# Products with v in groups of two key tiles, in every second step

## The chip, the cores and the metric

One core of one Trainium2 chip. The metric is the device time of one execution in microseconds (us), of inputs in device memory to the output there.

## The reference

Two attention blocks over x of 4 batches x 512 tokens x 256 features, conditioned on a vector `emb` per batch. Layer 0 has 8 heads and linear attention (softmax of q over features, of k over tokens, `att = k^T v`, `y = q att`). Layer 1 has 16 heads of 16 features and ordinary softmax attention; the change lies in it. Cut to what matters:

```
xn = layer_norm(x); q, k, v = xn @ q_w + q_b, xn @ k_w + k_b, xn @ v_w + v_b     # (B, 512, 16, 16)
att = einsum('bnhl,bmhl->bnmh', q, k) + (1 - mask) * -1e6
att = softmax(att, axis=m)
y = einsum('bnmh,bmhl->bnhl', att, v)
h = layer_norm(y) * (1 + scale) + shift
x = x + silu(h) @ out_w + out_b
```

## The kernel before, in words

Everything is written out by hand, engine by engine, with semaphores; each engine takes its instructions in the order of the program. Layer 0 runs first (some 150 us) and isn't touched in its order.

Layer 1 works one batch per turn (`turn(pre, att_b, post)`): the attention of batch `att_b`, and beside it the projections of the next batch `pre` and the output of the batch before, `post`. The turns are `turn(0, None, None)`, `turn(1, 0, None)`, `turn(2, 1, 0)`, `turn(3, 2, 1)`, `turn(None, 3, 2)` and `last_post`; below, the four with an attention are called the first to the last attention turn. A turn has 16 steps s, step s = 4 g + m: g is a group of four heads (of G = 4), m a tile of 128 keys (of NT = 4). Each step has four inner steps hh (of HG = 4). In each of them TensorE makes a pair:

- `scores` (L1311): k tile x all 512 queries, one head, into one of three PSUM banks. ScalarE takes the exponential of it (L653) into `probs`. Product u waits for the exponential of u - 3.
- `maximum` (L1282): the scores of a head in the other orientation, 6 steps ahead of use, into one of two PSUM banks. VectorE takes the row maximum (L963). Product i waits for the maximum of i - 2. After 16 of them the maxima are split (`split_max`), turned by TensorE (`turn_max`, L1295, at hh = 1 of steps 2, 6, 10, 14), copied (L661) and sent by DMA into `q_stack` for the scores of the next four heads, from which they are then taken off inside the product.

At hh = 1 of step s stands `weigh(s - 1)` (L1327): four products v x probabilities (float32, two instructions each), one for each head, into four strips of 32 partitions of one PSUM bank (`OUTPUT`), summed over the four key tiles. After the fourth, ScalarE copies the bank (`take_o`, L682, at steps 4, 8, 12 and 0), and TensorE turns it (`turn_o`, L1341, at steps 5, 9, 13 and 1) for the division on VectorE (`normalise`, L982 and L983). `probs` holds the tiles of two steps.

Between the inner steps stands side work, through one PSUM bank (`SIDE`): `side(s, 0)` at hh = 2 and `side(s, 1)` at hh = 0 of the next step. Steps 1, 2: transposes of the next batch's normalised x. Steps 3, 4, 7, 8: its q and k (L1137). Steps 11, 12: its v (L1151). Steps 5, 6: transposes for the batch before; 9, 10: its output projection (L1151). ScalarE reads the side bank at hh = 0 of the step behind (`read_side`), and there also makes the tanh (step 7) and the splitting casts to bfloat16 (L568 at steps 5 and 9, L572 at steps 7 and 11). VectorE takes statistics of `pre` in step 0 and of `post` in step 3, and normalises in steps 1 and 4; the reciprocal root between is on GpSimd (L469).

The functions that the diff touches, and those that call them:

Of the kernel before, what the change touches and what calls it, by code (L numbers as in the profile page):

```python
# [10 lines left out]
P = 128  # L11
B, T, D, TE = 4, 512, 256, 512
NT = T // P
KT = D // P
# [8 lines left out]
R_MAX = R_MASK + 3  # L23
K_MAX = R_MAX
K_EXP = R_MAX + 2
PROBS = 2

PLACES_Q = (slice(0, 3), slice(3, 5), slice(5, 6))
PLACES_K = (slice(1, 6, 2), slice(2, 5, 2), slice(0, 1))
# [31 lines left out]
def build(nc, a, out):  # L61
    with ExitStack() as ctx:
        def sb(name, shape, dt=F32):
            return ctx.enter_context(nc.sbuf_tensor(name, shape, dt))
# [18 lines left out]
        w_v1 = sb("w_v1", [P, KT, D])  # L83
        probs = sb("probs", [P, PROBS, HG, T])
        cols = sb("cols", [P, N_COLS])
# [59 lines left out]
        in_probs = lambda at, n: probs_room[:, at * T:(at + n) * T]  # L145
        qv = in_probs(0, 4).rearrange("p (n d) -> p n d", d=2 * D)
        k_exp = in_probs(4, KT).rearrange("p (f t) -> p f t", t=T)
        q_exp = in_probs(6, 2).rearrange("p (n d) -> p n d", d=D)
        q_t = sb("q_t", [P, KT, T])
        k_tok = sb("k_tok", [P, NT, D])  # L150
        mask0_wide = sb("mask0_wide", [P, T])
        att = sb("att", [P, KT, P])
        k_negmax = sb("k_negmax", [P, KT])
        k_sum = sb("k_sum", [P, KT])
# [92 lines left out]
        STEPS = G * NT  # L247
# [23 lines left out]
        def first(b):  # L271
            return isinstance(b, int) and b == 0
# [31 lines left out]
        def rows_turned_at(pre, att_b, s):  # L304

            if att_b is None:
                return (pre if s == FIRST_MAXIMA + HG else None, 0)
            if s % NT != 2:
                return (None, 0)
            return (att_b, s // NT + 1) if s // NT + 1 < G else (pre, 0)  # L310
# [224 lines left out]
        def _(act):  # L535
# [109 lines left out]
            def exponential(b, s, hh):  # L645
                u = HG * s + hh
                act.wait_ge(s_ps.sem, s_ps.at(b, u + 1))

                if s >= PROBS:
                    act.wait_ge(probs_used.sem, probs_used.at(b, s - PROBS + 1))  # L650
                elif not first(b):
                    act.wait_ge(probs_used.sem, probs_used.at(b - 1, STEPS + s - PROBS + 1))
                nc.scalar.activation(probs[:, s % PROBS, hh, :], ps[:, SCORES + u % 3, :], ACT.Exp  # L653
                                     ).then_inc(probs_ready.sem, 1)
# [20 lines left out]
            def take_o(b, g):  # L675
                act.wait_ge(probs_used.sem, probs_used.at(b, NT * (g + 1)))

                if g >= 2:
                    act.wait_ge(o_tp_ps.sem, o_tp_ps.at(b, g - 1))
                elif not first(b):  # L680
                    act.wait_ge(o_tp_ps.sem, o_tp_ps.at(b - 1, G + g - 1))
                nc.scalar.copy(o_sb[:, g % 2, :], ps[:, OUTPUT, :]).then_inc(o_copied.sem, 1)  # L682

            def read_side(pre, post, s):

                if post is not None and s in XN_POST:
                    modulate(1, post, XN_POST.index(s), SIDE)
                    if s == XN_POST[-1]:
                        tanh(1, post)
                if pre is not None:  # L690
                    what, k = piece(pre, s)
                    if what == "xn":
                        take_xn_t(1, pre, k, SIDE)
                    if what == "qk":
                        take_qk(pre, k // 2, k % 2, SIDE)
                        if k % 2 == 1:
                            first_part(pre, k // 2)
                    seconds = FIRST_SECOND_PART if first(pre) else SECOND_PART
                    if s in seconds:
                        second_part(pre, seconds[s])  # L700

            def turn(pre, att_b, post, beside=lambda s: None):
                for s in range(STEPS):
                    beside(s)
                    for hh in range(HG):
                        if att_b is not None:
                            exponential(att_b, s, hh)
                        if hh == 0:
                            read_side(pre, post, s - 1)
                        if hh == 1 and att_b is not None and s in (4, 8, 12):  # L710
                            take_o(att_b, s // NT - 1)
                        if hh == 2 and post is not None and s == 0:
                            take_o(post, G - 1)
                        row_b, row_g = rows_turned_at(pre, att_b, s)
                        if hh == 2 and row_b is not None:
                            take_max_row(row_b, row_g)
                        if hh == 2 and pre is not None and s >= STEPS - 2:
                            mask_v(pre, s - (STEPS - 2))
                        if hh == 3 and att_b is not None and s <= 1:
                            mask_v(att_b, 2 + s)  # L720
# [360 lines left out]
        def _(pe):  # L1081
# [232 lines left out]
            def weigh(b, s):  # L1314

                g, m = divmod(s, NT)
                if g == 0:
                    pe.wait_ge(v1_ready.sem, v1_ready.at(b, m + 1))
                if m == 0:

                    if g >= 1:
                        pe.wait_ge(o_copied.sem, o_copied.at(b, g))
                    elif not first(b):
                        pe.wait_ge(o_copied.sem, o_copied.at(b - 1, G))
                for hh in range(HG):
                    pe.wait_ge(probs_ready.sem, probs_ready.at(b, HG * s + hh + 1))
                    last = mm(ps[32 * hh:32 * hh + 32, OUTPUT, :], v1[:, m, g * HG + hh, :], probs[:, s % PROBS, hh, :],  # L1327
                              start=(m == 0), stop=(m == NT - 1))
                last.then_inc(probs_used.sem, 1)
# [67 lines left out]
            def turn(pre, att_b, post, beside=lambda s: None):  # L1397
                for s in range(STEPS):
                    beside(s)
                    b, g, m = maxima_at(pre, att_b, s)  # L1400
                    for hh in range(HG):
                        if att_b is not None:
                            scores(att_b, s, hh)
                        if b is not None:
                            maximum(b, g, m, hh)
                            if att_b is None:
                                keep_warm(1, 2)
                            elif first(att_b) and s < 2:

                                keep_warm(1, TURNED)  # L1410
                        if hh == 0:
                            side(pre, post, s - 1, 1)
                            if att_b is not None and s in (5, 9, 13):
                                turn_o(att_b, s // NT - 1)
                            if post is not None and s == 1:
                                turn_o(post, G - 1)
                        if hh == 1:

                            if att_b is not None and s >= 1:
                                weigh(att_b, s - 1)  # L1420
                            if post is not None and s == 0:
                                weigh(post, STEPS - 1)
                        if hh == 1:
                            row_b, row_g = rows_turned_at(pre, att_b, s)
                            if row_b is not None:
                                turn_max(row_b, row_g)
                        if hh == 2:
                            side(pre, post, s, 0)

            def last_post():  # L1430
                b = B - 1
                weigh(b, STEPS - 1)
                turn_o(b, G - 1)
                keep_warm(WARM_LAST_NORM, OUTPUT)
                for j in range(2):
                    for f in range(KT):
                        for n in (2 * j, 2 * j + 1):
                            pe.wait_ge(tail["xn"], n + 1)
                            last = nc.tensor.transpose(ps[:, KT * j + f, (n % 2) * P:(n % 2 + 1) * P],
                                                       xn[1][:, n, f * P:(f + 1) * P], ident)  # L1440
                        last.then_inc(tail["tp"], 1)
                keep_warm(WARM_LAST_TANH, OUTPUT)
                for j in range(2):
                    pe.wait_ge(tail["silu"], j + 1)
                    for n in (2 * j, 2 * j + 1):
                        last = tokens(ps[:, OUT_BANKS[j], (n % 2) * D:(n % 2 + 1) * D], tanh_h, w_out[1], n, D)
                    last.then_inc(tail["out"], 1)
# [43 lines left out]
```

## Time and profile before

| | |
|---|---|
| median of 3 runs | 2117.03 us (435.0, 2117.05, 2117.03) |
| the profiled execution, its own time | 432.13 us |
| its span | 430.3 us |
| TensorE granted clock, mean | 0.988 |
| busy share: TensorE, VectorE, ScalarE, GpSimd | 91%, 75%, 57%, 21% |

The span is from the first to the last instruction of the profiled execution. A busy share is the time in which an engine has an instruction under way; ends of matrix products are modelled, and one product overlaps the next. Times in the rows are us from the start of the span; in brackets stands for how long an engine was idle before, and what ended it.

### The profile page before, as it was taken

To read this page: it belongs to the slowest core of one execution; us is meant where nothing else is said; L and a number is where in the kernel's file an instruction comes from. 1 tells how busy PE (TensorE), PEld (TensorE's weight loads), DVE (VectorE), ACT (ScalarE), POOL (GpSimd) and SP (SyncE) were. 2 spreads that over 40 slices of the span, in tenths; PEclk is the share of its full clock that TensorE was granted. 3 is DMA by queue.
4 is the path that set the end of the run, shared out by engine and by line. 5 is a ranking of instruction groups with operands and counts; after the bars stand their busy time and mean duration, and the time that the engine had idled before them with its cause. 6 is when DMAs were issued, how large, how long until landed. Compare 5 with 4: busy or idle time off the path is not lost.

```text
span 430.3 us, 6494 instructions
## 1 busy us (share of the span) xinstructions
PE 393.4 (91%) x1944; PEld 180.1 (42%) x1944; DVE 323.3 (75%) x694; ACT 245.7 (57%) x431; POOL 89.9 (21%) x82
## 2 busy tenths in 40 slices
PE   6988989899958999999989999988999998899996
PEld 2465564744725223334323434523334532233334
DVE  3888979897377896767888877789878786978123
ACT  1242635415522157776667887577797667667742
POOL 2963031230351010252011242101134100100010
PEclk9989999999999999999999999999999999989999
DMA  7930001000464020257220235620036622000101
GB/s 232 373 108 2 24 0 24 2 1 0 157 190 157 15 75 2 75 163 209 75 75 2 76 126 171 196 76 0 0 118 195 187 65 76 1 2 1 51 0 49
DMA packets 25768, 36.08 MB, mean 84 GB/s; under 512 B 2120, under 2 KB 21000, under 8 KB 25744
## 3 DMA queue, kind: packets, MB, share of 16 engines
q1 hardware_dynamic: 25744, 35.79, 26.9%
q8 instruction: 12, 0.20, 0.2%
q14 instruction: 12, 0.10, 0.1%
HBM read 20.96 MB, written 14.69 MB: 83 GB/s over the span
## 4 chain that ended last, share of the span: by engine, by line
PE 62%; DVE 21%; ACT 6%; issue 6%; POOL 3%; DMA 1%; DVEq 0%; ACTq 0%; SPq 0%; POOLq 0%
PE ps L1327 13%; PE ps L1151 11%; PE ps L1311 10%; PE ps L1282 10%; DVE row_max L963 8%; PE ps L1137 4%; PE ps L1122 3%; PE ps L1145 2%; DVE stats L775 2%; PE ps L1197 2%; ACT probs L653 2%; POOL rstd L469 2%; PE ps L1341 2%; DVE xn_in L798 2%; DVE xn_mid L798 1%
## 5 line engine op out<-in xcount | busy, mean ns | idle before, releaser
L963 DVE TENSOR_REDUCE row_max<-ps 128x1 f32<-128x512 f32 x256 | 167.6, 686 | 45.1 <-PE ps L1282 44.4
L653 ACT ACTIVATE probs<-ps 128x512 f32<-128x512 f32 x256 | 142.2, 594 | 63.0 <-PE ps L1311 62.2
L1282 PE MATMUL ps<-k_stack,q_stack 99*128 99x512 bf16 x256 | 98.3, 384 | 7.7 <-DVE row_max L963 5.8
L1311 PE MATMUL ps<-q_stack,k_stack 101*128 101x512 bf16 x256 | 96.5, 383 | 5.0 <-ACT probs L653 5.0
L1327 PE MATMUL ps<-probs,v 128*32 128x512 f32 x512 | 70.9, 611 | 0.0
L1311 PEld LDWEIGHTS ps<-q_stack,k_stack 101*128 101x128 bf16 x256 | 24.6, 98 | 67.0 <-ACT probs L653 34.5
L1282 PEld LDWEIGHTS ps<-k_stack,q_stack 99*128 99x128 bf16 x256 | 25.0, 98 | 55.5 <-DVE row_max L963 38.0
L467 POOL TENSOR_TENSOR var_eps<-mean_var,eps_col 128x4 f32<-128x4 f32 x15 | 3.0, 199 | 175.7 <-DVE mean_var L782 175.7
L1151 PE MATMUL ps<-w_out,tanh_h 128*128 128x256 f32 x128 | 30.6, 380 | 0.2
L481 POOL TENSOR_TENSOR qk_rest<-qk,qk_part 128x1024 f32<-128x1024 f32 x8 | 17.1, 2134 | 57.2 <-ACT qk_part L568 57.2
L1151 PE MATMUL ps<-w_qv,xn_t 128*128 128x512 f32 x64 | 28.8, 592 | 0.0
L1087 PE MATMUL ps<-zeros 128*128 128x512 bf16 x88 | 27.1, 404 | 1.2 <-DVE zeros L744 1.2
L1151 PEld LDWEIGHTS ps<-w_out,tanh_h 128*128 128x128 f32 x128 | 24.1, 190 | 6.7 <-DVE tanh_h L808 1.8
L484 POOL TENSOR_TENSOR qk_part<-qk_rest,qk_part 128x1024 bf16<-128x1024 f32 x8 | 17.0, 2128 | 41.4 <-ACT qk_part L572 41.4
L543 ACT ACTIVATE xn_t<-ps,cols 128x512 f32<-128x512 f32 x16 | 11.9, 771 | 19.5 <-PE ps L1122 19.0
L1327 PEld LDWEIGHTS ps<-probs,v 128*32 128x32 f32 x512 | 11.2, 108 | 22.9 <-issue 18.8
L560 ACT ACTIVATE qk<-ps,cols 128x512 f32<-128x512 f32 x16 | 11.0, 688 | 16.8 <-PE ps L1137 16.8
L579 ACT ACTIVATE probs<-probs,k_negmax 128x512 f32<-128x512 f32 x8 | 5.8, 722 | 24.8 <-DVE k_negmax L841 24.8
L475 POOL TENSOR_TENSOR x<-x,vec 128x1024 f32<-128x1024 f32 (+1 forms) x8 | 18.9, 2362 | 0.0
L661 ACT COPY max_row<-ps 8x512 bf16<-8x512 bf16 x16 | 8.9, 559 | 16.0 <-PE ps L1295 16.0
L1151 PEld LDWEIGHTS ps<-w_qv,xn_t 128*128 128x128 f32 x64 | 11.9, 190 | 13.9 <-issue 13.9
L1151 PE MATMUL ps<-w_v,xn_t 128*128 128x256 f32 x64 | 16.9, 387 | 0.8 <-ACT qk L560 0.8
(113 smaller groups left out, 502.3 us busy)
## 6 DMA issues: line engine op xcount, KB each, us to landing
scratch<-qk_part SPq DMA_DIRECT2D x16, 384.0 KB, 2.9
q_stack<-scratch SPq DMA_DIRECT2D x16, 384.0 KB
k_stack<-scratch SPq DMA_DIRECT2D x16, 384.0 KB
scratch<-qk_part SPq DMA_DIRECT2D x16, 256.0 KB, 2.5
scratch<-qk_part SPq DMA_DIRECT2D x16, 128.0 KB, 1.8
x<-in_x SPq DMA_DIRECT2D x1, 1536.0 KB, 13.2
out<-x SPq DMA_DIRECT2D x3, 512.0 KB, 3.6
mask_wide<-in_mask_BxSx_fk SPq DMA_DIRECT2D x4, 256.0 KB, 3.1
```

The costliest lines, as they stand in the source:

```text
L475: nc.gpsimd.tensor_tensor(tokens_of(b), tokens_of(b), bias_out[:, layer:layer + 1, :].to_broadcast([P, NT, D]), ALU.add).then_inc(plus_rea ...
L481: nc.gpsimd.tensor_tensor(qk_rest[:, f, :, :], qk[:, f, :, :], qk_part[:, 0, f, :, :], ALU.subtract).then_inc(rest_ready.sem, 1)
L484: nc.gpsimd.tensor_tensor(qk_part[:, 2, f, :, :], qk_rest[:, f, :, :], qk_part[:, 1, f, :, :], ALU.subtract).then_inc(part2_ready.sem, 1)
L653: nc.scalar.activation(probs[:, s % PROBS, hh, :], ps[:, SCORES + u % 3, :], ACT.Exp).then_inc(probs_ready.sem, 1)
L963: nc.vector.tensor_reduce(row_max[:, g, n, m:m + 1], ps[:, MAXIMA + i % 2, :], AX.X, ALU.max).then_inc(a_read.sem, 1)
L1087: mm(ps[:, bank, :], zeros[:, 0:P], zeros[:, :], start=True, stop=True)
L1122: last = nc.tensor.transpose(ps[:, bank, n * P:(n + 1) * P], xn[i % 2][:, n, f * P:(f + 1) * P], ident)
L1137: last = mm(ps[:, bank, :], wt[:, half, o * P:(o + 1) * P], xn_t[1][:, half, :], start=(half == 0), stop=(half == KT - 1))
L1151: last = mm(out_cols, left[:, f, n * P:(n + 1) * P], wt[:, f, 0:width], start=(f == 0), stop=(f == KT - 1))
L1282: mm(ps[:, MAXIMA + i % 2, :], q_stack[0:K_MAX, h, n * P:(n + 1) * P], k_stack[0:K_MAX, h, :], start=True, stop=True).then_inc(a_ps.sem, 1)
L1311: mm(ps[:, SCORES + u % 3, :], k_stack[0:K_EXP, g * HG + hh, m * P:(m + 1) * P], q_stack[0:K_EXP, g * HG + hh, :], start=True, stop=True). ...
L1327: last = mm(ps[32 * hh:32 * hh + 32, OUTPUT, :], v1[:, m, g * HG + hh, :], probs[:, s % PROBS, hh, :], start=(m == 0), stop=(m == NT - 1))
```

## The change

`weigh` is called in even steps only, twice: in step s for the key tiles of steps s - 2 and s - 1 (and at step 0 of the next turn for 14 and 15). `probs` holds four steps' tiles for this. In even steps the first half of the side work goes from hh = 2 to hh = 3, and `take_o` goes from hh = 1 to hh = 2. Three tensors of layer 0 now share the room of `probs`.

```diff
--- before.py
+++ after.py
@@ -23,7 +23,7 @@
 R_MAX = R_MASK + 3
 K_MAX = R_MAX
 K_EXP = R_MAX + 2
-PROBS = 2
+PROBS = 4
 
 PLACES_Q = (slice(0, 3), slice(3, 5), slice(5, 6))
 PLACES_K = (slice(1, 6, 2), slice(2, 5, 2), slice(0, 1))
@@ -146,9 +146,9 @@
         qv = in_probs(0, 4).rearrange("p (n d) -> p n d", d=2 * D)
         k_exp = in_probs(4, KT).rearrange("p (f t) -> p f t", t=T)
         q_exp = in_probs(6, 2).rearrange("p (n d) -> p n d", d=D)
-        q_t = sb("q_t", [P, KT, T])
-        k_tok = sb("k_tok", [P, NT, D])
-        mask0_wide = sb("mask0_wide", [P, T])
+        q_t = in_probs(8, KT).rearrange("p (f t) -> p f t", t=T)
+        k_tok = in_probs(10, 2).rearrange("p (n d) -> p n d", d=D)
+        mask0_wide = in_probs(12, 1)
         att = sb("att", [P, KT, P])
         k_negmax = sb("k_negmax", [P, KT])
         k_sum = sb("k_sum", [P, KT])
@@ -707,7 +707,7 @@
                             exponential(att_b, s, hh)
                         if hh == 0:
                             read_side(pre, post, s - 1)
-                        if hh == 1 and att_b is not None and s in (4, 8, 12):
+                        if hh == 2 and att_b is not None and s in (4, 8, 12):
                             take_o(att_b, s // NT - 1)
                         if hh == 2 and post is not None and s == 0:
                             take_o(post, G - 1)
@@ -1414,21 +1414,24 @@
                                 turn_o(att_b, s // NT - 1)
                             if post is not None and s == 1:
                                 turn_o(post, G - 1)
-                        if hh == 1:
-
-                            if att_b is not None and s >= 1:
+                        if hh == 1 and s % 2 == 0:
+
+                            if att_b is not None and s >= 2:
+                                weigh(att_b, s - 2)
                                 weigh(att_b, s - 1)
                             if post is not None and s == 0:
+                                weigh(post, STEPS - 2)
                                 weigh(post, STEPS - 1)
                         if hh == 1:
                             row_b, row_g = rows_turned_at(pre, att_b, s)
                             if row_b is not None:
                                 turn_max(row_b, row_g)
-                        if hh == 2:
+                        if hh == (3 if s % 2 == 0 else 2):
                             side(pre, post, s, 0)
 
             def last_post():
                 b = B - 1
+                weigh(b, STEPS - 2)
                 weigh(b, STEPS - 1)
                 turn_o(b, G - 1)
                 keep_warm(WARM_LAST_NORM, OUTPUT)
```

## Rows read from the trace of the kernel before

**Rows 1.** Windows, one per attention turn: length, then busy us (instructions) by engine.
```profile
156.56:222.05 65.49, 62.62 (x332) 23.36 (x331) 49.31 (x98) 46.69 (x85) 12.21 (x8) 1.00 0.33 98
...
222.05:291.94 69.89, 66.24 (x353) 27.30 (x352) 57.08 (x119) 50.20 (x90) 13.41 (x10) 1.00 0.33 100
...
361.82:415.10 53.28, 49.78 (x269) 17.05 (x268) 31.68 (x70) 37.32 (x71) 1.22 (x2) 0.97 0.03 11
```

**Rows 2.** The group of row maxima on VectorE, over the whole span.
```profile
L963 DVE TENSOR_REDUCE row_max<-ps 128x1 f32<-128x512 f32 x256 | 167.6, 686 | 45.1 <-PE ps L1282 44.4
```

**Rows 3.** Timeline, steps 13 and 14 of the first attention turn, all engines.
```profile
206.59 0.60 PE L1341 MATMUL ps<-consts,o_sb 128*128 128x128 f32 x4
...
207.56 1.06 PE L1327 MATMUL ps<-probs,v 128*32 128x512 f32 x8
...
208.27 0.25 DVE L982 RECIPROCAL o_rec<-ps 128x16 f32<-128x16 f32 x1
...
208.55 0.39 PE L1311 MATMUL ps<-q_stack,k_stack 101*128 101x512 bf16 x1
...
208.55 0.42 DVE L983 TENSOR_TENSOR y<-ps,o_rec 128x256 f32<-128x256 f32 x1
...
208.78 0.38 PE L1282 MATMUL ps<-k_stack,q_stack 99*128 99x512 bf16 x1
...
209.20 1.29 DVE L963 TENSOR_REDUCE row_max<-ps 128x1 f32<-128x512 f32 x2 [0.22 <-PE ps L1282]
...
210.03 0.38 PE L1282 MATMUL ps<-k_stack,q_stack 99*128 99x512 bf16 x1 [0.22 <-DVE row_max L963]
...
210.54 0.39 PE L1282 MATMUL ps<-k_stack,q_stack 99*128 99x512 bf16 x1
...
210.86 1.06 PE L1327 MATMUL ps<-probs,v 128*32 128x512 f32 x8
```

**Rows 4.** Timeline, TensorE, second attention turn: v products at even steps (without step 10).
```profile
218.40 1.07 PE L1327 MATMUL ps<-probs,v 128*32 128x512 f32 x8
...
227.30 1.06 PE L1327 MATMUL ps<-probs,v 128*32 128x512 f32 x8
...
235.47 1.06 PE L1327 MATMUL ps<-probs,v 128*32 128x512 f32 x8
...
244.23 1.07 PE L1327 MATMUL ps<-probs,v 128*32 128x512 f32 x8
...
253.02 1.06 PE L1327 MATMUL ps<-probs,v 128*32 128x512 f32 x8
...
272.44 1.06 PE L1327 MATMUL ps<-probs,v 128*32 128x512 f32 x8
...
280.76 1.06 PE L1327 MATMUL ps<-probs,v 128*32 128x512 f32 x8
...
288.29 1.07 PE L1327 MATMUL ps<-probs,v 128*32 128x512 f32 x8
```

**Rows 5.** Timeline, steps 7 and 8 of that turn, ScalarE and TensorE.
```profile
247.78 0.76 ACT L549 ACTIVATE half_h<-ps,film_now 128x512 f32<-128x512 f32 x1
...
249.25 1.02 PE L1137 MATMUL ps<-xn_t,w_q 128*128 128x512 f32 x2
...
249.53 1.03 ACT L572 CAST qk_part<-qk_rest 128x1024 bf16<-128x1024 f32 x1
...
250.47 2.05 ACT L653 ACTIVATE probs<-ps 128x512 f32<-128x512 f32 x4
...
251.20 0.38 PE L1311 MATMUL ps<-q_stack,k_stack 101*128 101x512 bf16 x1 [0.50 <-ACT probs L653]
```

**Rows 6.** Timeline, step 1 of that turn, GpSimd and TensorE.
```profile
222.82 1.02 POOL L469 TENSOR_TENSOR rstd<-var_eps,minus_half 128x4 f32<-128x4 f32 x1
...
224.41 0.66 PE L1130 MATMUL ps<-consts,xn_in 128*128 128x128 f32 x2 [0.76 <-DVE xn_in L798]
```

**Rows 7.** Timeline, TensorE in step 5 of the last turn.
```profile
378.19 1.87 PE L1327 MATMUL ps<-probs,v 128*32 128x512 f32 x8
```

## The prediction, made before the change was built

> **What bounds the kernel now.** I read first the windows, one per attention turn, then the timeline of single steps, and last the waits inside them. The four turns take 65.49, 69.89, 69.88 (the third repeats the second) and 53.28 us, 258.5 of the 430.3 us span; the change leaves the rest alone. In the second turn TensorE is busy 66.24 of 69.89 us, VectorE 57.08 and ScalarE 50.20 [rows 1]. That looks like a kernel bound by TensorE, but the timeline says more. One turn is 16 steps; a step has four pairs (one product for the scores, one for the maxima), one group of products with v, and in steps 1 to 12 side work. TensorE takes everything in program order, so two small stores decide whether it may go on: the maxima have two PSUM banks and the scores three. A maximum pair i can't be issued before VectorE has read pair i-2.
>
> The rows of a step without side work show this [rows 3]. Products of a pair start 0.23 us apart (208.55, 208.78), so a pair is 0.44 us. VectorE starts on a maximum 0.42 us after its product (209.20), and keeps at it 0.69 us alone [rows 2] or 0.6 us from start to start in a run (1.29 for two). The third maximum product waits until 210.03, which is 0.83 us after VectorE began the first. So a run of pairs goes at VectorE's 0.6 us and not at TensorE's 0.44: three or more pairs in a row cost TensorE some 0.2 us each, unless other TensorE work stands between them. The group with v is such other work: it takes TensorE from 207.56 to 208.55, 0.99 us, in which VectorE catches up.
>
> **What the change does to TensorE alone.** A group with v holds 8 instructions that run in four column strips at once, two passes deep. Its row is 1.06 us long; the tail by which a lone row overlaps its follower is 0.39 - 0.23 = 0.16 us, so its two passes stream for about 0.86 to 0.9 us [rows 3]. From the start of the group to the next score is 0.99, so 0.13 is lost at its end, and it begins 0.32 us after the last maximum product instead of 0.22 (210.54 to 210.86), so 0.10 is lost at its start. A second group directly behind the first pays neither: a pair of groups takes 0.10 + 0.99 + 0.86 = 1.95 us instead of 2 x 1.09 = 2.18. Saved: 0.23 us x 32 pairs = 7.4 us, if all of it lies on the path. The row says 0.23 us for going into the four-strip form and out of it. The Trainium skill (TensorEngine Tiling, Key Properties) has the reason: "Changing tiling mode (not just tile) drains the TensorE". By that rule alone the change gives the 7.4 us; the same page (PSUM Bottleneck) warns that with packed products the copy out of PSUM may become the bottleneck, which speaks against it.
>
> **What it moves.** In every even step TensorE is now away from the pairs for 1.85 us (0.99 + 0.86), in odd steps not at all. VectorE has at most two maxima in hand when the double group begins, 1.2 us of work, and gets the next one 1.85 + 0.22 + 0.42 = 2.5 us after its start: it stands still for up to 1.2 us every two steps, where before it was at most 1.6 - 1.2 = 0.4 us twice. And in the odd steps nothing covers VectorE's other work. So I go through the two-step cycles, from one double group to the next. Before, by the starts of the groups in even steps, they take 8.90 (0 to 2), 8.17, 8.76, 8.79, 19.42 for the two from 8 to 12, 8.32 and 7.53 us (14 to the next 0) [rows 4].
>
> Cycle 0 to 2. The transposes at step 1 wait for a chain: statistics on VectorE in step 0, the reciprocal root on GpSimd (1.02 us from 222.82), the normalisation on VectorE, then the transposes at 224.41 with TensorE idle for 0.76 us before [rows 6]. The group at step 1 ran inside this wait. The double group at step 0 comes ahead of the statistics and delays the whole chain by its second 0.86 us, and step 1 has nothing to fill the wait with (0.76 becomes about 1.8). Price +0.86.
>
> Cycle 6 to 8. In step 7 ScalarE does the modulation at 247.78, a tanh, and the second cast from 249.53 (1.03), and only then the exponentials, from 250.47. The score product at 251.20, first of step 8, needs the first of these, and TensorE idles 0.50 us for it, although step 7 had a group as a filler [rows 5]. The start of this ScalarE work follows the side work of step 7, which follows the double group of step 6: 0.86 us later. The filler is gone (the wait becomes 0.50 + 1.09 = 1.6). Price +0.86.
>
> Cycle 12 to 14, counted from the score product behind the double group. Maximum products at 0.22 and 0.66, half a side piece (1.02 - 0.16 = 0.86, [rows 5]) to 1.74, a pair with its maximum at 1.96, the second half to 3.04, the turning of the output (0.60 - 0.16 = 0.44, [rows 3]) to 3.48, the maximum of the second pair of step 13 at 3.70. VectorE starts on it at 4.12, then does the division of the output (0.7 us, from 208.27 to the end of the row at 208.55), and the next maxima from 5.4 and 6.05. The first maximum product of step 14 thus goes at 5.4 + 0.83 = 6.2 and the second at about 6.8, and the group at 7.1. Cycle: 1.85 + 7.1 = 8.95 against 8.32, +0.6. The three small operations on the maxima that follow (an estimate, 0.6 us) lie beside the double group.
>
> The other cycles, in the same way. 2 to 4 holds statistics behind each maximum of step 3: VectorE is not idle but late at the double group, TensorE waits twice, estimate +0.5. 4 to 6: four normalisations in step 4, the division and the split in step 5, a POOL chain in front, +0.7. 8 to 12: side halves of 0.86 stand between the pairs everywhere, nothing waits, and the saving comes through, with the wait behind one silu hidden: -0.6 for both. 14 to 0: the first score product of the next turn waits for the last exponential of this one whatever the order; the double group adds 0.86, and ScalarE loses an idle time of 0.5: +0.4. Sum for a turn: 0.86 + 0.5 + 0.7 + 0.86 - 0.6 + 0.6 + 0.4 = +3.3 us, twice +6.6.
>
> First turn: the same in 0 to 2 (+0.86) and at the end (+0.4); three cycles with a division as in 12 to 14 (+1.8), the others about +0.3: +3.4. Last turn: +2.0, of which 6 to 8 is near +1, and the six steps without maxima, where ScalarE is late and three banks don't carry it over 1.85 us, another +0.9; its step 5 ran on a slow clock and is in the balance below.
>
> Moved with it: the copy of the output on ScalarE goes behind one more exponential, whose score product follows the double group, so it waits for nothing that it did not wait for; the side work of even steps goes one pair later, behind which nobody is late. Nothing changes its order on the queues of SP and GpSimd. The row maxima of the next four heads, turned behind the double group of steps 2, 6, 10, have one group less between them and the scores that need them (step 4, 8, 12): 0 to 0.9 us each; I take 0, since six pairs of 0.6 us still stand between. Four tiles of probabilities are what the double group needs to be free of new waits; by themselves they get no gain here, since the exponentials [rows 5] are held by scores and not by used tiles. The tensors of layer 0 that now lie in the probabilities' room are read before the first exponential is written: 0. End: the last group but one runs while the last exponential is computed, 0 to -0.5 us, kept at 0.
>
> **Sum**: 3.4 + 6.6 + 2.0 = +12.0 us. The profiled execution took 432.13 us itself (span 430.3), so 444.1. The lowest of the runs shown, 435.0, lies 2.9 us above that; the other two lie 1682 us higher, which no part of the trace answers to, so I set the forecast against 435.0: 447 us, 2.8% slower. The chip tells about 2% from no change.
>
> **Rivals.**
> (a) TensorE's own time decides, and the banks absorb the rest: -7.4 us where every saving is on the path, 427.6 us (-1.7%). For it: TensorE is busy 66 of 70 us [rows 1]. Against it: the waits at 210.03 and 251.20. If half of the stalls come (19.4 us of stalls have to come for +12, the half is 9.7), the time is 435 - 7.4 + 9.7 = 437. This is the way to not slower; chance 0.34 for within 2%, and 0.06 for faster by over 2%, which needs over 8.7 us, more than the rows give, say through waits of ScalarE and VectorE that also go.
> (b) The double group starves VectorE and ScalarE: my forecast, +9 to +18; chance 0.48.
> (c) The same, and TensorE's clock falls in the longer waits. In step 5 of the last turn, behind waits, a group took 1.87 us instead of 1.06 [rows 7], and the clock of this turn is 0.97 against 1.00 [rows 1]. With the products around it one such fall costs about 1.3 us; cycles 0 to 2 and 6 to 8 have waits of 1.6 to 1.8 us in three or four turns each. Four falls: 447 + 5 = 452; chance 0.1. The Trainium skill (TensorE: Matmul & The Clock Gate, Part 1) has the two clock states that the row shows, and puts a fall down to idle stretches.
> (d) The change doesn't do what it says: the second group pays the 0.23 us too (its weights can't be loaded while the first streams). Then +12 + 7.4 = 454; chance 0.02.
>
> The point from which (b) decides over (a) is how often three or more pairs stand in a row behind VectorE work: in five of eight cycles by my count.
>
> **Range.** 434 to 457: from half of the stalls, less 3, to (c) and (d). Faster by over 2% 0.06, within 2% 0.34, slower by over 2% 0.60 (0.48 + 0.10 + 0.02).
>
> **What would show it.** The v row of 16 instructions is about 1.9 us long, and the next score starts 1.85 us behind its start. A maximum product in odd steps is preceded by waits for row_max, a score product at the start of step 8 by 1.6 us of waiting for probs, the transposes of step 1 by 1.8 us. Turns 2 and 3 take 73 us each. I am wrong if these turns are at or under 70 us, which means that VectorE's lateness at the double group is repaid inside it.

## The result, and the profile after

The changed kernel took 449.19 us in the median of four executions (444.92 to 449.82). Against the kernel before, on the same chip, the ratio is 1.032 [1.021, 1.043]: slower by 3.2%. Two of the four executions of the kernel before read 2117 us and are left out of every comparison; the other two are 433.87 and 435.0. The forecast was 447 us, 434 to 457.

First lines of the page of the kernel before, then of the changed one. VectorE and ScalarE have no more work than before. TensorE is busy for 8.1 us more (393.4 to 401.5) in a span that is 17.7 us longer: so part of the added time is waiting, and part is products that take longer, which the clock will explain.

```profile
span 430.3 us, 6494 instructions
...
PE 393.4 (91%) x1944; PEld 180.1 (42%) x1944; DVE 323.3 (75%) x694; ACT 245.7 (57%) x431; POOL 89.9 (21%) x82
```

```profile
span 448.0 us, 6492 instructions
...
PE 401.5 (90%) x1938; PEld 185.5 (41%) x1944; DVE 321.8 (72%) x694; ACT 243.1 (54%) x431; POOL 90.0 (20%) x82
```

Below, a "double group" is the two groups with v that now stand together in an even step. Windows of the changed kernel, cut where a middle turn and the last one begin with their double group (columns as in [rows 1]; the last but two is the granted clock). A middle turn takes 75.09 us for 69.89, at a clock of 0.95 for 1.00. The last window, 59.57 us, begins and ends at other groups than the one in [rows 1] and can't be compared with it.

```profile
222.68:297.77 75.09, 69.08 (x353) 28.82 (x352) 57.03 (x119) 49.54 (x90) 13.43 (x10) 0.95 0.30 93
373.03:432.60 59.57, 53.41 (x297) 18.82 (x296) 33.84 (x74) 38.90 (x75) 1.22 (x2) 0.96 0.04 12
```

Timeline of the changed kernel, TensorE, second attention turn: the double groups, answering to [rows 4].

```profile
222.68 2.93 PE L1327 MATMUL ps<-probs,v 128*32 128x512 f32 x16
...
225.54 0.39 PE L1311 MATMUL ps<-q_stack,k_stack 101*128 101x512 bf16 x1
...
242.93 1.92 PE L1327 MATMUL ps<-probs,v 128*32 128x512 f32 x16
...
251.85 1.92 PE L1327 MATMUL ps<-probs,v 128*32 128x512 f32 x16
...
280.52 1.92 PE L1327 MATMUL ps<-probs,v 128*32 128x512 f32 x16
...
289.39 1.92 PE L1327 MATMUL ps<-probs,v 128*32 128x512 f32 x16
```

Two things are to be seen. A double group is 1.92 us long, 0.86 more than a single one, so the saving inside it is there. And the one at 222.68 took 2.93: TensorE stood at 1.2 GHz there. The next score product started 2.86 us behind its start and not 1.85.

Steps 0 and 1 of that turn in the changed kernel, answering to [rows 6]: TensorE waits 0.77 us for a maximum bank and 0.93 us for the normalised x, with a little work between. Before, it waited 0.76 us for the normalised x there, and 0.56 us more for a later part of it at 226.61.

```profile
228.97 1.02 POOL L469 TENSOR_TENSOR rstd<-var_eps,minus_half 128x4 f32<-128x4 f32 x1
...
229.24 0.39 PE L1282 MATMUL ps<-k_stack,q_stack 99*128 99x512 bf16 x1 [0.77 <-DVE row_max L963]
...
230.56 0.65 PE L1130 MATMUL ps<-consts,xn_in 128*128 128x128 f32 x2 [0.93 <-DVE xn_in L798]
```

Steps 6 to 8 in the changed kernel, answering to [rows 5]. The modulation at 256.26 and the tanh hold ScalarE as before. The first score product of step 8 now waits 1.05 us instead of 0.50, and the side product at 257.07 already waits 0.18 us for its bank.

```profile
256.26 0.76 ACT L549 ACTIVATE half_h<-ps,film_now 128x512 f32<-128x512 f32 x1
...
257.07 1.13 PE L1137 MATMUL ps<-xn_t,w_q 128*128 128x512 f32 x2 [0.18 <-ACT half_h L549]
...
258.01 1.03 ACT L572 CAST qk_part<-qk_rest 128x1024 bf16<-128x1024 f32 x1
...
258.94 2.05 ACT L653 ACTIVATE probs<-ps 128x512 f32<-128x512 f32 x4
...
259.68 0.38 PE L1311 MATMUL ps<-q_stack,k_stack 101*128 101x512 bf16 x1 [1.05 <-ACT probs L653]
```

From the starts of the first score product of each step, in the second attention turn, come the lengths of the steps in us. The row "changed" is the changed kernel in its second profile (`e8_after_again`, below), the row "dummies" the one with dummy products (`e5_warm`).

| step | 0 | 1 | 2 | 3 | 4 | 5 | 6 | 7 | 8 | 9 | 10 | 11 | 12 | 13 | 14 | 15 |
|---|---|---|---|---|---|---|---|---|---|---|---|---|---|---|---|---|
| before | 2.85 | 5.06 | 4.27 | 4.04 | 4.56 | 4.75 | 3.57 | 4.67 | 4.56 | 5.49 | 4.78 | 4.58 | 4.57 | 4.15 | 3.51 | 4.48 |
| changed | 5.35 | 5.16 | 6.03 | 3.46 | 5.42 | 3.87 | 4.61 | 4.67 | 5.42 | 3.91 | 5.86 | 3.83 | 5.43 | 3.35 | 4.86 | 3.84 |
| dummies | 3.71 | 5.06 | 5.13 | 3.45 | 5.42 | 3.87 | 4.61 | 4.66 | 5.42 | 3.91 | 5.86 | 3.83 | 5.44 | 3.35 | 4.85 | 3.84 |

The change should cost 0.86 us in each even step and give back 1.09 in each odd one. With the dummies, which keep the clock up, steps 6, 10 and 14 cost more, 1.04, 1.08 and 1.34 us. Steps 1 and 7 give back nothing, and 3, 5, 11, 13 and 15 give back 0.59, 0.88, 0.75, 0.80 and 0.64; only step 9, with 1.58, gives back more than its group.

### The profile page after: what moved, and what is told of

Same layout as the page of the kernel before. It is cut to its first block, busy times and chain, and to the rows that moved or that the text cites. A ratio compares the mean times of both kernels' runs of the same rounds, so it can differ in the third digit from the quotient of the medians.

```text
span 448.0 us, 6492 instructions
## 1 busy us (share of the span) xinstructions
PE 401.5 (90%) x1938; PEld 185.5 (41%) x1944; DVE 321.8 (72%) x694; ACT 243.1 (54%) x431; POOL 90.0 (20%) x82
## 4 chain that ended last, share of the span: by engine, by line
PE 56%; DVE 21%; ACT 8%; issue 8%; DMA 3%; POOL 2%; SPq 1%; ACTq 0%; DVEq 0%
PE ps L1327 15%; PE ps L1151 10%; DVE row_max L963 8%; PE ps L1311 8%; PE ps L1282 8%; PE ps L1137 5%; ACT probs L653 3%; PE ps L1122 2%; DMA probs<-in_mask_BxSx_fk 2%; PE ps L1197 2%; DVE stats L775 2%; PE ps L1145 2%; PE ps L1341 1%; PE ps L1207 1%; DVE xn_in L798 1%
## 5 line engine op out<-in xcount | busy, mean ns | idle before, releaser
L963 DVE TENSOR_REDUCE row_max<-ps 128x1 f32<-128x512 f32 x256 | 165.9, 684 | 60.5 <-PE ps L1282 59.9
L653 ACT ACTIVATE probs<-ps 128x512 f32<-128x512 f32 x256 | 141.3, 595 | 89.2 <-PE ps L1311 88.7
L1282 PE MATMUL ps<-k_stack,q_stack 99*128 99x512 bf16 x256 | 101.6, 397 | 11.3 <-DVE row_max L963 8.4
L1311 PE MATMUL ps<-q_stack,k_stack 101*128 101x512 bf16 x256 | 98.5, 391 | 10.0 <-ACT probs L653 9.0
L1327 PE MATMUL ps<-probs,v 128*32 128x512 f32 x512 | 67.4, 646 | 0.0
L1327 PEld LDWEIGHTS ps<-probs,v 128*32 128x32 f32 x512 | 14.5, 117 | 36.6 <-issue 29.0
L1087 PE MATMUL ps<-zeros 128*128 128x512 bf16 x82 | 26.0, 416 | 1.5 <-DVE zeros L744 1.2
L1137 PE MATMUL ps<-xn_t,w_q 128*128 128x512 f32 x32 | 16.8, 612 | 1.6 <-ACT xn_t L543 1.2
```

Of the source, the lines that this page charges most:

```text
L963: nc.vector.tensor_reduce(row_max[:, g, n, m:m + 1], ps[:, MAXIMA + i % 2, :], AX.X, ALU.max).then_inc(a_read.sem, 1)
L1087: mm(ps[:, bank, :], zeros[:, 0:P], zeros[:, :], start=True, stop=True)
L1137: last = mm(ps[:, bank, :], wt[:, half, o * P:(o + 1) * P], xn_t[1][:, half, :], start=(half == 0), stop=(half == KT - 1))
L1282: mm(ps[:, MAXIMA + i % 2, :], q_stack[0:K_MAX, h, n * P:(n + 1) * P], k_stack[0:K_MAX, h, :], start=True, stop=True).then_inc(a_ps.sem, 1)
L1311: mm(ps[:, SCORES + u % 3, :], k_stack[0:K_EXP, g * HG + hh, m * P:(m + 1) * P], q_stack[0:K_EXP, g * HG + hh, :], start=True, stop=True). ...
```

## The experiments

Each ran beside the kernel before on the same chip: the first four on one chip (before: 432.28 us), the next four on a second (431.93), the last three on a third (432.3). The first four set in which steps the groups are doubled.

**`e1_room`: the store of four tiles alone.**

```diff
-PROBS = 2
+PROBS = 4
...
-                        if hh == 1 and att_b is not None and s in (4, 8, 12):
+                        if hh == 2 and att_b is not None and s in (4, 8, 12):
                             take_o(att_b, s // NT - 1)
```

Expected: 

> Four tiles of probabilities and the shared room as in the change, take_o at hh = 2, but a single group with v in every step. Theory (the order of the double groups makes the loss): within 0.3% of the kernel before, 434 to 436 us. Rival (the shared room delays layer 0, or the larger store costs ScalarE its exponentials): most of the 15 us stays, 440 to 450 us.

Measured 432.51 us, ratio 1.000 [0.998, 1.003]. The room, the store and the move of `take_o` cost and bring nothing. The loss is in the order of TensorE's work.

**`e2_not_at_waits` and `e3_only_at_waits`: five double groups and the other three.**

```diff
+DOUBLE = (4, 6, 10, 12, 14)
...
-                        if hh == 1 and s % 2 == 0:
...
+                        if hh == 1 and (s + 1) % STEPS not in DOUBLE:
...
+                            if att_b is not None and s >= 1:
+                                if s in DOUBLE:
+                                    weigh(att_b, s - 2)
                                 weigh(att_b, s - 1)
```

The edit is against the changed kernel; e3 has `DOUBLE = (0, 2, 8)`.

Expected of e2: 

> Double groups in steps 4, 6, 10, 12, 14 only; single groups in 15, 0, 1, 2, 7, 8 and 9, so the waits of steps 1 and 7 have their filler again. Theory: the lost fillers and the clock falls that begin in these waits are most of the loss; what stays is the waiting for VectorE, about +1.5 us in a turn: 437 to 441 us, clock near that of before (0.985). Rival (VectorE starves behind every double group alike): five eighths of the loss stay, 443 to 445 us.

Expected of e3: 

> Double groups in steps 0, 2 and 8 only, all others single: the complement of the kernel with five. Theory: +0.86 in steps 0 to 2 and +0.86 in step 7 of each turn, and the clock falls of the turn's start, 440 to 446 us at a clock under 0.98. Rival (starving alike): three eighths of the loss, 439 us, at the clock of before.

Measured: e2 436.34 us, 1.009 [1.006, 1.012], clock 0.988 in all but one execution. e3 442.01 us, 1.024 [1.018, 1.029], clock 0.969 to 0.98 (439.2 to 444.31, the slower the lower the clock). So +4.1 and +9.7 us, together 13.8 of the 15.4 us by which the changed kernel is behind on the second chip. Three of eight double groups make two thirds of the loss, and they bring the low clock with them. e2 was a little under its range.

**`e4_two_places`: double groups in steps 10 and 12 alone.**

```diff
+DOUBLE = (10, 12)
```

Expected: 

> Double groups only in steps 10 and 12, where half pieces of side work of 0.86 us stand between the pairs. Theory: 0.22 us saved for each of some six double groups and nothing lost, 432.5 to 434.5 us, 0 to 0.4% under the kernel before. Rival (a double group starves VectorE anywhere): 1 to 3 us over it.

Measured 432.82 us, 1.002 [0.999, 1.005], no change that can be told; the saving of some 1.3 us (0.22 for each of six double groups) didn't come. In the second turn step 9 gives back 1.1, step 10 costs 1.08, step 11 gives back 0.75, step 12 costs 0.86: +0.1 in place of -0.44. The timeline shows two reasons. In step 10 a maximum product starts 0.43 us behind the score product and not 0.22 (261.48), for VectorE. And in step 11 of this kernel VectorE still reads the side bank (the residual sum, from 268.53 to 269.22) when TensorE comes to the next side piece, which can't begin before 269.37; with a group in between it was never early.

```profile
268.53 0.69 DVE L818 TENSOR_TENSOR x<-ps,x 128x512 f32 x1 [0.29 <-PE ps L1152]
...
269.37 1.10 PE L1152 MATMUL ps<-w_v,xn_t 128*128 128x256 f32 x4
...
272.57 1.92 PE L1328 MATMUL ps<-probs,v 128*32 128x512 f32 x16
```

**`e5_warm`: dummy products (of zeros, into the free side bank) in three waits, beside `e8_after_again`, the changed kernel on that chip.**

```diff
+                        if att_b is not None and post is not None and s == 0 and hh == 0:
+                            keep_warm(4, SIDE)
                         if att_b is not None:
                             scores(att_b, s, hh)
...
+                            if att_b is not None and post is not None and pre is not None and s == 1 and hh == 2:
+                                keep_warm(3, SIDE)
                             maximum(b, g, m, hh)
...
+                            if att_b is not None and post is not None and pre is not None and s == 1:
+                                keep_warm(3, SIDE)
                             side(pre, post, s, 0)
```

Expected: 

> The changed kernel with dummy products of zeros into the side bank inside three waits of a turn: 4 ahead of the first score product of a turn, 3 ahead of the third maximum product of step 1, 3 ahead of its transposes. They take 0.22 us each in waits of 1.15, 0.77 and 0.93 us. Theory (clock falls begin in these waits and cost about 2 us in each of the two middle turns): the clock of these turns goes from 0.95 to 1.00 and the time falls to 442 to 446 us. Rival (the falls are not what the time is lost by, or the dummies lengthen the path): 449 us or more.

Expected of the changed kernel again: 

> The changed kernel once more, on the chip of the dummies and the short maxima, as their reference. All theories: 445 to 450 us, with a time that goes with the granted clock (0.96 to 0.976).

Measured: e5 441.78 us, 1.022 [1.015, 1.029]; e8 447.35 us, 1.034 [1.027, 1.041]. More work, 5.6 us less time. The windows of steps 0 and 1 of the second turn: first the changed kernel, steps 0 and 1 and then step 2, at a clock of 0.83 and 0.73,

```profile
219.45:229.96 10.51, 8.69 (x38) 2.79 (x39) 7.00 (x19) 4.74 (x10) 1.22 (x2) 0.83 0.22 67
229.96:235.99 6.03, 5.99 (x33) 2.14 (x32) 3.87 (x11) 3.31 (x7) 0.00 (x0) 0.73 0.01 3
```

then the one with dummies, steps 0 and 1, at 1.00:

```profile
220.68:229.45 8.77, 8.24 (x44) 3.06 (x45) 6.91 (x19) 4.53 (x10) 1.22 (x2) 1.00 0.29 81
```

Where the fall begins is in the timeline. In the changed kernel the first score product of the turn comes after a wait of 1.16 us and is 0.60 us long, and the double group behind it 2.72; those at full clock are 0.39 and 1.92.

```profile
219.45 0.60 PE L1311 MATMUL ps<-q_stack,k_stack 101*128 101x512 bf16 x1 [1.16 <-ACT probs L653]
...
221.26 2.72 PE L1327 MATMUL ps<-probs,v 128*32 128x512 f32 x16
...
223.91 0.39 PE L1311 MATMUL ps<-q_stack,k_stack 101*128 101x512 bf16 x1
```

With dummies the trace shows three of the four in this wait, and the wait for the transposes is filled too:

```profile
219.59 0.81 PE L1087 MATMUL ps<-zeros 128*128 128x512 bf16 x3
...
220.68 0.39 PE L1311 MATMUL ps<-q_stack,k_stack 101*128 101x512 bf16 x1 [0.28 <-ACT probs L653]
...
221.65 1.92 PE L1327 MATMUL ps<-probs,v 128*32 128x512 f32 x16
...
227.44 0.81 PE L1087 MATMUL ps<-zeros 128*128 128x512 bf16 x3
...
228.53 0.65 PE L1130 MATMUL ps<-consts,xn_in 128*128 128x128 f32 x2 [0.28 <-DVE xn_in L798]
```

The middle turn goes from 75.07 to 72.41 us. So two falls a turn, between 1.2 and 2.4 GHz, cost 2.7 us of it, and the order itself 2.5 us (72.41 - 69.89). In the whole kernel the order costs 9.9 us (441.78 against 431.93) and what the dummies take away 5.6. A fall is not tied to one place: the first turn of this execution has one in steps 1 and 2 (68.65 us), which the changed kernel's second profile doesn't have (67.57).

**`e6_short_max_before` and `e7_short_max_after`: VectorE taken out.**

```diff
-                nc.vector.tensor_reduce(row_max[:, g, n, m:m + 1], ps[:, MAXIMA + i % 2, :], AX.X, ALU.max
+                nc.vector.tensor_reduce(row_max[:, g, n, m:m + 1], ps[:, MAXIMA + i % 2, 0:64], AX.X, ALU.max
```

Expected of e6: 

> The kernel before with row maxima of 64 of the 512 scores only (7 of 8 of this work on VectorE is left out), so that VectorE never holds TensorE. Theory: TensorE's own time and ScalarE decide, 424 to 430 us. Rival: 434 us, the maxima never mattered.

Expected of e7: 

> The changed kernel with the same short row maxima. Theory (part of the loss is the wait for VectorE behind its other work, part is the lost fillers, which stay): the distance to the kernel before with short maxima falls from 15 us to 6 to 9 us. Rival (all of the loss is starving of VectorE): the changed kernel is as fast as or faster than the other, by up to 7 us.

Measured 414.96 us (0.961 [0.954, 0.968]) and 427.77 us (0.988 [0.981, 0.995]). With the maxima at 222 ns instead of 686 the distance between the two orders falls from 15.4 to 12.8 us, not to 6 to 9. Neither expectation held: the maxima on VectorE cost the kernel 17 us, but almost nothing of what the new order loses hangs on them. The turns show it: without falls of the clock the order costs 2.0 us in the first turn (67.57 against 65.57) and 2.5 in a middle one with the long maxima, and 1.9 (64.10 against 62.16) and 2.5 (69.54 against 67.09, the third turn) with the short ones. The step from 15.4 to 12.8 goes with fewer falls: the profile of e7 has them at the start of two turns, that of e8 has five. What binds TensorE in place of VectorE is ScalarE. The groups of the two kernels, first without the double groups, then with (columns as in [rows 2]): the score products' wait for the exponentials goes from 5.3 to 12.3 us and ScalarE's for scores from 51.7 to 72.8; the busy time of products with v goes from 71.9 to 64.3, the 7.6 us that the change does save.

```profile
L653 ACT ACTIVATE probs<-ps 128x512 f32<-128x512 f32 x256 | 141.7, 595 | 52.4 <-PE ps L1311 51.7
...
L1311 PE MATMUL ps<-q_stack,k_stack 101*128 101x512 bf16 x256 | 96.3, 382 | 5.8 <-ACT probs L653 5.3 <-DMA q_stack<-max_row 0.4
...
L1327 PE MATMUL ps<-probs,v 128*32 128x512 f32 x512 | 71.9, 605 | 0.0
```

```profile
L653 ACT ACTIVATE probs<-ps 128x512 f32<-128x512 f32 x256 | 140.1, 596 | 73.0 <-PE ps L1311 72.8
...
L1311 PE MATMUL ps<-q_stack,k_stack 101*128 101x512 bf16 x256 | 96.6, 384 | 14.5 <-ACT probs L653 12.3 <-DMA q_stack<-max_row 1.4
...
L1327 PE MATMUL ps<-probs,v 128*32 128x512 f32 x512 | 64.3, 619 | 0.0
```

Two of these waits in the third turn of e7, in steps 3 and 5. The first is for the side bank, which ScalarE still reads (`read_side`), the second for an exponential:

```profile
298.91 1.13 PE L1137 MATMUL ps<-xn_t,w_q 128*128 128x512 f32 x2 [0.36 <-ACT xn_t L543]
...
309.61 0.39 PE L1311 MATMUL ps<-q_stack,k_stack 101*128 101x512 bf16 x1 [0.44 <-ACT probs L653]
```

**`e9_before_warm`: dummies in the kernel before.**

```diff
+                        if att_b is not None and post is not None and s == 0 and hh == 0:
+                            keep_warm(3, SIDE)
...
+                            if pre is None and (s, hh) == (4, 3):
+                                keep_warm(4, SIDE)
+                            if pre is None and (s, hh) == (5, 0):
+                                keep_warm(1, SIDE)
                             maximum(b, g, m, hh)
```

Expected: 

> The kernel before with dummy products of zeros in two of its own waits: 3 ahead of the first score product of turns two to four of the attention, 4 and 1 in steps 4 and 5 of the last turn, where its clock fell. Theory: the single fall of the last turn goes, 430.5 to 431.5 us at a clock of 0.992, some 0.3% under the kernel before. Rival (dummies lengthen the path by what they take, 3 x 0.66 + 1.1 us): 434 to 435 us.

Measured 432.27 us, 1.000 [0.998, 1.002]. In the profiled execution step 5 of the last turn takes 4.03 us where it took 5.62 in the kernel before, the one with the slow group of [rows 7]. But its twelve executions lie between 429.57 us (clock 0.995) and 433.94 (0.984), as those of the kernel before do (430.09 to 433.84). That fall need not be in each of them: `e1_room`, with the same order on TensorE, has none in that step (4.03 us) and one in step 2 of the second turn (5.85 for 4.27). And layer 0, which I did not touch, has its own: a clock of 0.97 from 100 to 150 us in both kernels. A miss: nothing to be gained that can be measured.

**`e10_side_back`: the side work of even steps back at its place.**

```diff
-                        if hh == (3 if s % 2 == 0 else 2):
+                        if hh == 2:
                             side(pre, post, s, 0)
```

Expected: 

> The changed kernel with the first half of the side work of even steps back at hh = 2. It tells whether the move of the side work is part of the loss. Theory (only the grouping matters): within 2 us of the changed kernel, 445 to 449 us. Rival (the moved half makes the odd steps late at the side bank): 441 to 444 us.

Measured 445.85 us, 1.033 [1.028, 1.038]; every step of the middle turns is within 0.05 us of the changed kernel's in e8. The move costs nothing and hides nothing.

**`e11_dummies_step7`: the removed group's time put back as dummies.**

```diff
+                        if hh == 1 and s == 7 and att_b is not None and post is not None:
+                            pe.wait_ge(max_row_ready.sem, max_row_ready.at(att_b, 3))
+                            keep_warm(5, TURNED)
```

Expected: 

> The changed kernel with 5 dummy products (1.09 us, as long as a single group with v) where the change took the group out of step 7, in the two middle turns and the last. Theory (the removed group lay in a wait for ScalarE, its removal saved nothing): step 7 keeps its 4.67 us and the time stays within 1 us of the changed kernel's. Rival (TensorE's own time counts there): 3 x 1.09 = 3.3 us more.

Measured 446.82 us, 1.034 [1.030, 1.037]; step 7 takes 4.66 us with the 1.1 us of dummies and 4.67 without. The dummies (four of the five in the trace) stand ahead of the second half of step 7, and the wait for the exponential, 1.05 us in the changed kernel, is 0.51, what it was in [rows 5]:

```profile
253.04 0.75 ACT L549 ACTIVATE half_h<-ps,film_now 128x512 f32<-128x512 f32 x1
...
253.19 1.02 PE L1087 MATMUL ps<-zeros 128*128 128x512 bf16 x4
...
255.73 2.05 ACT L653 ACTIVATE probs<-ps 128x512 f32<-128x512 f32 x4
...
256.46 0.38 PE L1311 MATMUL ps<-q_stack,k_stack 101*128 101x512 bf16 x1 [0.51 <-ACT probs L653]
```

This shows the filler at work: a group with v there is free, and taking it out saves nothing.

## Why the prediction was right or wrong

**The direction held, the mechanism in part, and that the time came so close was luck.** Slower was forecast and measured, 447 against 449.19 us; the distance to the kernel before is 15.4 us on the chip where both ran four and seven times, where I had 12.0. But the 12.0 was for the order alone, which costs 9.9, and the clock, which I had given a chance of 0.1 and nothing in the sum, costs the other 5.6: a term too large and a term left out nearly cancel. The terms for the middle turn, from double group to double group, in us against [rows 4]; the last row is e7 against e6, both with short maxima, in the third turn, with 14 to 0 taken ahead of it:

| cycle | 0 to 2 | 2 to 4 | 4 to 6 | 6 to 8 | 8 to 12 | 12 to 14 | 14 to 0 | sum |
|---|---|---|---|---|---|---|---|---|
| forecast | 0.86 | 0.5 | 0.7 | 0.86 | -0.6 | 0.6 | 0.4 | 3.3 |
| changed kernel | 2.43 | 0.75 | 0.16 | 0.86 | -0.40 | 0.55 | 0.85 | 5.2 |
| with dummies | 0.86 | 0.27 | 0.16 | 0.86 | -0.40 | 0.55 | 0.23 | 2.5 |
| short maxima | 0.86 | 0.39 | 0.36 | 0.86 | -0.15 | -0.08 | 0.22 | 2.5 |

**The saving in the double group**: 0.23 us forecast for each pair; the groups' busy time fell by 7.6 us for 32 pairs with the short maxima (and by 3.5, 70.9 to 67.4, from the kernel before to the changed one, whose slow groups take the rest back). Right.

**The lost fillers**: +0.86 in steps 0 to 2 and +0.86 in steps 6 to 8, both to the hundredth once the clock is kept up. In the first turn I priced the former too, and it is 0 there (step 1 takes 5.26 us for 5.25): that turn has no batch before it, and so no double group at step 0 that could delay the chain. The first turn comes to +2.0 instead of +3.4. e11 shows the second directly; for the first, six dummies (1.3 us) in step 1 left its length at 5.06 us.

**Waits for VectorE**: mis-sized, and put at the wrong places. I had +0.5 and +0.7 for cycles 2 to 4 and 4 to 6, and they cost 0.27 and 0.16. Nor was it VectorE: with short maxima these two cost more, 0.39 and 0.36, and the waits that are longest there are for the side bank and for an exponential, both ScalarE's, as in the rows of e7 above. VectorE does hold cycle 12 to 14, as forecast: 0.55 us (+0.6 forecast), and -0.08 once the maxima are short. The row, from the kernel with dummies:

```profile
285.39 0.39 PE L1282 MATMUL ps<-k_stack,q_stack 99*128 99x512 bf16 x1 [0.61 <-DVE row_max L963]
```

So the point on which I wrote that the matter turns, runs of three pairs behind VectorE, was the wrong one. ScalarE, which gets no score for 1.85 us and has three banks, is the engine that I priced only in steps 7 and 14 to 0 and in the last turn. The Trainium skill (TensorEngine Tiling, PSUM Bottleneck) warns that with faster packed products the copy out of PSUM may become the bottleneck. This trace does not bear that out for the copy of the output (`take_o`): TensorE waits for it 0.7 us in the kernel before and 1.4 in the changed one. ScalarE has no more to copy than before; it stands still for longer, its wait for scores going from 62.2 to 88.7 us, and what it does then comes late. That is read from the rows: no run made ScalarE's work shorter.

**The clock**: the step that failed. I saw waits of 1.6 to 1.8 us coming (they came in two pieces each, 0.77 and 0.93, 0.18 and 1.05 us) and a fall priced at 1.3 us, and gave it 0.1 and no part in the sum. In each middle turn there are falls at the first score product (after a wait of 1.16 us for an exponential) and at the end of step 1, together 2.7 us. The first of these waits was 0.92 us in the kernel before (1.01 ahead of the last turn) and had no fall behind it; the change made it only 0.2 us longer, since step 15 has no group ahead of it any more. It stood in my cycle 14 to 0 as a wait that stays "whatever the order"; so I asked for its length and not for what it does to the clock. With (c) in the sum the forecast would have been 452. e5 shows that the falls go when the waits are filled. What decides whether a given wait brings a fall is not shown, and its length alone does not: of the 18 waits of 1.15 to 1.31 us at the start of a turn in the profiles, 14 had a fall behind them and four had none; of the 15 of 0.92 to 1.01 us, in kernels that begin a turn as the one before does, none had. Two rows of the four, the first of e7, the second of e3, with products at full clock behind the wait:

```profile
284.36 0.39 PE L1311 MATMUL ps<-q_stack,k_stack 101*128 101x512 bf16 x1 [1.22 <-ACT probs L653]
```

```profile
290.10 0.39 PE L1312 MATMUL ps<-q_stack,k_stack 101*128 101x512 bf16 x1 [1.15 <-ACT probs L654]
```

The Trainium skill (TensorE: Matmul & The Clock Gate, Part 1) has the two clocks, 1.2 and 2.4 GHz, and puts the lower one down to an idle TensorE. The trace agrees as far as it goes, with products of 0.60 to 0.63 us for 0.38 behind the waits.

**The arrival of the row maxima**, which I priced at 0, is 0 in the middle turns. In the last turn the score product at 419.88 waits 0.64 us for the transfer, an effect within the bound of 0 to 0.9:

```profile
416.96 0.56 ACT L661 COPY max_row<-ps 8x512 bf16<-8x512 bf16 x1
...
417.54 1.19 SPq L383 DMA_DIRECT2D q_stack<-max_row  x2
...
419.88 0.60 PE L1311 MATMUL ps<-q_stack,k_stack 101*128 101x512 bf16 x2 [0.64 <-DMA q_stack<-max_row]
```

**Not foreseen**: the handing over of the side bank. In an odd step without a group its reader is late for the next side piece (0.18 us at 257.07 after the change, 0.36 at 298.91 in e7; step 11 in e4). It comes in steps 3, 7 and 11, and it is part of why even the two best places gave nothing.

**Rivals.** (a), TensorE's own time, fell: its 7.6 us came and were outweighed. (d) fell with the 1.92 us rows. (b) and (c) hold together, (b) more through ScalarE than through VectorE. What stays open: how the order's cost outside of steps 0 to 2, 6 to 8 and 12 to 14 divides to the hundredth, since short maxima take VectorE away and let ScalarE bind more; and why one wait is followed by a fall of the clock and another of the same length is not.

## What to carry to other kernels

A small piece of work between two waits is worth its time only if TensorE would not have waited there anyway: before batching such pieces to save a fixed cost, list for each of them what stands behind it, and count as saved only those that have no wait behind them. A piece that is moved out of a wait is paid twice, where it goes to, and by the engines that it starves there. And where a change lengthens waits of TensorE, put a fall of its clock into the sum and not among the rivals; dummy products inside the wait show in one run what it costs.

## What the runs showed of the hardware

- Column strips: two groups of four float32 products, 512 columns wide, take 1.92 us back to back and 1.06 us alone; going into the four-strip form and out of it costs 0.23 us, and the second group's weights are loaded beside the first's products.
- The clock: in the second profile of the changed kernel it fell to 1.2 GHz at the first product after a wait of 1.16 us, with full-speed products again at 223.91, 4.5 us behind that one (219.45), and fell a second time behind two more waits (0.76 and 0.93 us). The waits of 0.92 and 1.01 us at the same place in the kernel before had none behind them; nor had waits of 1.15 us in e3 and one of 1.22 in e7. Between executions of one kernel the time goes with the granted clock: 444.92 us at 0.976, 448.62 at 0.965, 449.76 at 0.960.
- Dummy products in waits made a kernel 5.6 us faster than the same kernel without them; in the kernel before, at a clock of 0.988, they changed nothing that can be measured.
